# Causal attention on one core: heads in pairs on row halves, four query chunks in the column groups, PV two rounds at a time

**Profile.** One profiled execution on the slowest core, in us unless ns is written; L12 is line 12 of the kernel. 1 busy time (PEld: TensorE's weight loads), 2 busy tenths in 40 slices (PEclk: granted clock), 3 DMA queues, 4 the chain that ended last, 5 costly groups with the idle time before them and its releaser, 6 DMA issues. The chain is left out here.

```text
span 3058.6 us, 59817 instructions
## 1 busy us (share of the span) xinstructions
PE 2683.0 (88%) x17048; PEld 1981.6 (65%) x17048; DVE 1908.3 (62%) x3913; ACT 1524.8 (50%) x3397; POOL 466.0 (15%) x417
## 2 busy tenths in 40 slices
PE   6699999999999999957785677699999999999980
PEld 5555555555555555536663536588899999999970
DVE  5576666666666666636765373543357777777763
ACT  3256665666666666634443120232356777767750
POOL 0100000000000000006766254370000000000007
PEclk9789999999999999978896798599999999999995
DMA  4511111111111111010000201430126655666635
GB/s 157 157 22 23 22 22 22 22 25 27 23 22 22 22 22 22 11 54 14 14 7 6 27 0 38 163 112 14 58 90 200 204 197 190 194 199 205 195 123 153
DMA packets 147123, 237.08 MB, mean 78 GB/s; under 512 B 14184, under 2 KB 82808, under 8 KB 143760
## 3 DMA queue, kind: packets, MB, share of 16 engines
q1 hardware_dynamic: 125856, 204.27, 23.4%
q0 software_dynamic: 6144, 16.79, 1.7%
q10 hardware_dynamic: 14960, 14.42, 1.4%
HBM read 174.56 MB, written 49.81 MB: 73 GB/s over the span
## 5 line engine op out<-in xcount | busy, mean ns | idle before, releaser
L587 DVE TENSOR_REDUCE maxes<-ps_m 128x1 f32<-128x512 f32 (+3 forms) x1280 | 732.7, 601 | 384.3 <-PE ps_m L694 197.5
L651 ACT ACTIVATE probs<-ps_s 128x512 f32<-128x512 f32 (+1 forms) x1280 | 644.9, 549 | 447.3 <-PE ps_s L711 217.2
L711 PE MATMUL ps_s<-q_stack,k_stack 128*128 128x512 f32 (+1 forms) x1280 | 550.4, 434 | 4.8 <-ACT probs L651 4.6
L691 PE MATMUL ps_m<-k_stack,q_stack 96*128 96x512 f32 (+3 forms) x1280 | 513.9, 406 | 25.5 <-DMA k_stack<-q_k_hi 25.1
L711 PEld LDWEIGHTS ps_s<-q_stack,k_stack 128*128 128x128 f32 x1280 | 245.8, 192 | 295.8 <-ACT probs L651 254.6
L727 PE MATMUL ps_o<-probs,v_stack 128*32 128x512 f32 (+1 forms) x2560 | 339.2, 562 | 0.5 <-ACT probs L651 0.5
L1984 ACT ACTIVATE moe_silu<-ex_ps_g 128x256 f32<-128x256 f32 (+3 forms) x376 | 158.0, 420 | 317.9 <-PE ex_ps_u L142 188.1
L691 PEld LDWEIGHTS ps_m<-k_stack,q_stack 96*128 96x128 f32 x1280 | 253.6, 198 | 49.8 <-issue 25.3
L140 PE MATMUL ex_ps_y<-moe_dnh,moe_hh 128*128 128x256 f32 (+1 forms) x880 | 271.2, 308 | 0.0
L1934 DVE TENSOR_TENSOR moe_h<-moe_silu,ex_ps_u 128x256 f32<-128x256 f32 (+1 forms) x329 | 153.3, 466 | 157.0 <-ACT moe_silu L1984 153.6
L141 PE MATMUL ex_ps_y<-moe_dnl,moe_hh 128*128 128x256 f32 (+1 forms) x880 | 248.3, 282 | 0.0
(11 more groups left out here) (240 smaller groups left out, 5360.7 us busy)
## 6 DMA issues: line engine op xcount, KB each, us to landing
moe_up<-in_w_up SPq DMA_DIRECT2D x80, 768.0 KB, 6.8
moe_up<-in_w_up SPq DMA_DIRECT2D x40, 512.0 KB, 7.0
moe_dn<-in_w_down SPq DMA_DIRECT2D x40, 512.0 KB, 3.8
moe_dn<-in_w_down SPq DMA_DIRECT2D x40, 384.0 KB, 3.2
slots_in<-moe_zero SPq DMA_DIRECT2D x39, 256.0 KB, 2.1
moe_rows<-slots_in SPq DMA_DIRECT2D x39, 256.0 KB, 6.1
slots_out<-moe_y ACTq DMA_DIRECT2D x39, 256.0 KB, 6.9
q_k_hi<-qkh SPq DMA_DIRECT2D x8, 1024.0 KB, 4.2
```

Of the source, the lines that this page charges most:

```text
L587: dve.reduce_max(maxes[:, i, c:c + 1], ps_m[:, (u + x) % 3, 0:w], AX.X).then_inc(max_used, PER_MAX)
L651: act.activation(probs[:, t % (2 * TPC), q0:], ps_s[:, (u + t) % 3, q0:], ACT.Exp, scale=SCALE)\
L691: mm = pe.matmul(ps_m[:, (u + x) % 3, 0:w], q_st[u][0:MROW, i * P:(i + 1) * P], k_st[u][0:MROW, c * CT:c * CT + w], start=True, stop=not d ...
L711: mm = pe.matmul(out[:, q0:], k_st[u][:, kt * P:(kt + 1) * P], q_st[u][:, c * CT + q0:(c + 1) * CT], start=True, stop=diag < 0)
```

**Old kernel.**

- time, median of 3 runs: 3059.14 us (3057.69 to 3060.99)
- the profiled execution: 3060.48 us, span 3058.6 us
- busy in the span: TensorE 88%, its weight loads 65%, VectorE 62%, ScalarE 50%, GpSimd 15%
- TensorE busy in 40 slices: 6699999999999999957785677699999999999980
- VectorE busy in 40 slices: 5576666666666666636765373543357777777763
- ScalarE busy in 40 slices: 3256665666666666634443120232356777767750
- granted TensorE clock in 40 slices: 9789999999999999978896798599999999999995

**Computes.**

```python
b, s, d = x.shape                       # 2, 2048, 256
qkv = (x @ qkv_w + qkv_b).reshape(b, s, 3, h, hd)
q, k, v = (qkv[:, :, 0], qkv[:, :, 1], qkv[:, :, 2])
logits = jnp.einsum('bqhd,bkhd->bhqk', q, k)
causal_mask = jnp.triu(jnp.ones((s, s), bool), 1)
logits = jnp.where(causal_mask, -jnp.inf, logits) * scale
att = jax.nn.softmax(logits, axis=-1)
out = jnp.einsum('bhqk,bkhd->bqhd', att, v).reshape(b, s, d)
return out @ out_w + out_b
```

**Patch.**

- Two heads run together as a pair, so the pipeline has 16 pairs instead of 32 heads. One head's stack lies on partitions 0 to 63 and the other's on 64 to 127 (`home`), without rows of zeros between; the maxima of pair i take for each head the other half than the exponentials' scores of pair i-1.
- A pair has 20 rounds of four score tiles. In a round each column group works on one chunk of 512 queries: group g on chunk g of the first head, then on chunk 3-g of the second.
- PV is issued in odd rounds, for two rounds together. `probs` holds 16 tiles instead of 8, `ps_s` two instead of three, and `ps_o` two.
- The masking matmuls are gone. VectorE adds the mask in the operation that takes the maximum of a diagonal tile (`tensor_tensor_reduce`), and GpSimd sets the exponentials of future keys to zero (`affine_select`), once a round. Diagonal tiles start at the first column that has a key, in steps of 128.
- The maximum is turned once a head instead of once a chunk, and `sums` makes 4 matmul calls a head with 72 columns instead of 16 with 18.
- Loops over heads are unrolled in the program. The constants, the loads and the zeroing of the stacks are changed to fit.

New lines, with the removed ones (those of the listing above) left out:

```diff
+    c[:, C_MASK + CT - P:C_MASK + CT] = np.where(i[None, :] > i[:, None], MASKED, 0)
+    for side in range(2):
+        for chunk in range(4):
+            group = 3 - chunk if side else chunk
+            for j in range(HD + 1):
+                c[32 * group + j, C_SEL + (side * 4 + chunk) * SELW + j] = 1
...
+ROUNDS = 20
+PT = ROUNDS * TPC
+def tiles_of_round(r):
+    def of_group(g):
+        return (0, g, r, g) if r < TPC * (g + 1) else (1, 3 - g, r - TPC * (g + 1), g)
+    return sorted((of_group(g) for g in range(4)), key=lambda t: t[2] // TPC != t[1])
+SCORES = [t for r in range(ROUNDS) for t in tiles_of_round(r)]
+OF_HEAD = [x for x, t in enumerate(SCORES) if t[0] == 0], [x for x, t in enumerate(SCORES) if t[0] == 1]
+MAX_OF = {x: (side, *MAXES[n]) for side in range(2) for n, x in enumerate(OF_HEAD[side])}
+FIRST = [of[0] for of in OF_HEAD]
+END = [of[-1] + 1 for of in OF_HEAD]
+DIAGONALS = [x for x in range(PT) if MAX_OF[x][1] // TPC == MAX_OF[x][2]]
+assert len(SCORES) == PT and sorted(MAX_OF) == list(range(PT))
...
+SCORED = STACK + 2
+HALF = P // 2
...
+        q_st = [sb(f"q_stack{u}", [P, SEQ], FR) for u in range(SETS)]
+        k_st = [sb(f"k_stack{u}", [P, SEQ], FR) for u in range(SETS)]
+        v_st = [sb(f"v_stack{u}", [P, SEQ // P, 32]) for u in range(4)]
+        probs = sb("probs", [P, 4 * TPC, CT])
+        max_out = sb("max_out", [P, 2, CT])
+        maxes = sb("maxes", [P, 2, SEQ // P, 4])
+        mx = sb("mx", [P, 2, SEQ // P])
+        mh = sb("mh", [SEQ // P, 2, P], FR)
+        ml = sb("ml", [SEQ // P, 2, P], FR)
...
+        ps_s = pb("ps_s", [P, 2, CT])
+        ps_o = pb("ps_o", [P, 2, CT])
...
+        def home(i, side):
+            return i % SETS, HALF * ((i + side) % 2)
...
+                def drop_future_keys(p, r):
+                    tiles = [x for x in range(TPC * r, TPC * (r + 1)) if SCORES[x][2] // TPC == SCORES[x][1]]
+                    first, n = tiles[0], len(tiles)
+                    at, q0 = (p * PT + first) % (4 * TPC), SCORES[first][2] % TPC * P
+                    pool.wait_ge(p_ready, p * PT + tiles[-1] + 1 + START)
+                    diagonal = probs[:, at:at + n, q0:q0 + P]
+                    pool.affine_select(diagonal, diagonal, pattern=[[0, n], [1, P]], base=0, channel_multiplier=-1,
+                                       compare_op=ALU.is_ge, fill=0.0).then_inc(p_masked, 1)
+                for i in range(PAIRS + 1):
+                    for r in range(ROUNDS):
+                        if r in (2, 6) and i < PAIRS:
+                            stage_v(i, r // 4)
+                        if i:
+                            drop_future_keys(i - 1, r)
...
+                def maximum(i, x):
+                    side, t, c, w = MAX_OF[x]
+                    dve.wait_ge(max_ps, i * PT + x + 1 + START)
+                    scored, out = ps_m[:, (i * PT + x) % 3, 0:w], maxes[:, side, t, c:c + 1]
+                    if x in DIAGONALS:
+                        nth = DIAGONALS.index(x)
+                        if i or nth >= 2:
+                            earlier = (i if nth >= 2 else i - 1) * PT + DIAGONALS[nth - 2]
+                            dve.wait_ge(max_used, earlier + 1 + START)
+                        dve.tensor_tensor_reduce(max_out[:, nth % 2, 0:w], scored,
+                                                 g.const[:, C_MASK + CT - w:C_MASK + CT], 1.0, -3e38, ALU.add, ALU.max,
+                                                 out).then_inc(max_used, 1)
+                    else:
+                        dve.reduce_max(out, scored, AX.X).then_inc(max_used, 1)
+                def maximum_of_head(i, side):
+                    dve.wait_ge(max_used, i * PT + END[side] + START)
+                    if i:
+                        dve.wait_ge(m_turned, 2 * i + side - 1 + START)
+                    dve.reduce_max(mx[:, side, :], maxes[:, side, :, :], AX.X).then_inc(head_max, 1)
+                def low(i, side):
+                    dve.wait_ge(m_hi, 2 * i + side + 1 + START)
+                    dve.scalar_tensor_tensor(out=ml[:, side, :], in0=turned, scalar=-1.0, in1=mh[:, side, :].bitcast(F32),
                                              op0=ALU.mult, op1=ALU.subtract).then_inc(m_lo, 1)
...
+                def step(i):
+                    now, before, old = i < PAIRS, 0 < i, 1 < i
+                    for r in range(ROUNDS):
+                        for k in range(TPC):
+                            if now:
+                                maximum(i, r * TPC + k)
+                            if r == 0 and k == 0 and before:
+                                maximum_of_head(i - 1, 1)
+                            if r == 1 and k == 1 and before:
+                                low(i - 1, 1)
+                            if r == 4 and k == 1 and old:
+                                reciprocals(2 * (i - 2) + 1)
+                            if r == 4 and k == 3 and old:
+                                normalise(2 * (i - 2) + 1)
+                            if r == 16 and k == 0 and now:
+                                maximum_of_head(i, 0)
+                            if r == 17 and k == 1 and now:
+                                low(i, 0)
+                            if r == 0 and k == 1 and old:
+                                reciprocals(2 * (i - 2))
+                            if r == 0 and k == 2 and old:
+                                normalise(2 * (i - 2))
...
+                def exp(p, x):
+                    q0 = max(SCORES[x][2] - SCORES[x][1] * TPC, 0) * P
+                    n = p * PT + x
+                    act.wait_ge(s_ps, n + 1 + START)
+                    if n >= 4 * TPC and x % TPC == 0:
+                        act.wait_ge(pv_done, n // TPC - 3 + START)
+                    act.activation(probs[:, n % (4 * TPC), q0:], ps_s[:, n % 2, q0:], ACT.Exp, scale=SCALE)\
                        .then_inc(p_ready, 1)
...
+                def copy_o(p, side):
+                    n = 2 * p + side
+                    act.wait_ge(pv_done, p * ROUNDS + END[side] // TPC + START)
+                    if n >= 2:
+                        act.wait_ge(fin_ps, n - 1 + START)
+                    act.activation(o_sb[:, side, :], ps_o[:, side, :], ACT.Copy).then_inc(o_copied, 1)
+                def step(i):
+                    now, before, old = i < PAIRS, 0 < i, 1 < i
+                    for r in range(ROUNDS):
+                        for k in range(TPC):
+                            if before:
+                                exp(i - 1, r * TPC + k)
+                            if r == 1 and k == 0 and before:
+                                high(i - 1, 1)
+                            if r == 2 and k == 0 and old:
+                                copy_o(i - 2, 1)
+                            if r == 17 and k == 0 and now:
+                                high(i, 0)
+                            if r == 18 and k == 0 and before:
...
+                def scores_for_max(i, x):
+                    side, t, c, w = MAX_OF[x]
+                    u, at = home(i, side)
+                    if x == FIRST[side]:
+                        pe.wait_ge(stack_in[2 * (i % 2) + side], (i // 2 + 1) * LOADS + START)
+                    if i * PT + x >= 3:
+                        pe.wait_ge(max_used, i * PT + x - 2 + START)
+                    pe.matmul(ps_m[:, (i * PT + x) % 3, 0:w], q_st[u][at:at + STACK, t * P:(t + 1) * P],
+                              k_st[u][at:at + STACK, c * CT:c * CT + w], start=True, stop=True).then_inc(max_ps, 1)
...
+                    pe.transpose(turned, mx[:, side, :], g.const[:, C_IDENT:C_IDENT + P]).then_inc(m_turned, 1)
+                def scores(p, x):
+                    side, c, kt, _ = SCORES[x]
+                    q0 = max(kt - c * TPC, 0) * P
+                    u, at = home(p, side)
+                    n = p * PT + x
+                    if x == FIRST[side]:
+                        pe.wait_ge(mrow_in[side], (p + 1) * 32 + START)
+                    if n >= 2:
+                        pe.wait_ge(p_ready, n - 1 + START)
+                    pe.matmul(ps_s[:, n % 2, q0:], k_st[u][at:at + SCORED, kt * P:(kt + 1) * P],
+                              q_st[u][at:at + SCORED, c * CT + q0:(c + 1) * CT], start=True, stop=True).then_inc(s_ps, 1)
+                def times_v(p, r):
+                    pe.wait_ge(p_ready, p * PT + (r + 1) * TPC + START)
+                    pe.wait_ge(p_masked, p * ROUNDS + r + 1 + START)
+                    if r == 0:
+                        pe.wait_ge(v_in, 2 * p + 2 + START)
+                        pe.wait_ge(o_copied, max(2 * p - 1, 0) + START)
+                    if r == FIRST[1] // TPC:
+                        pe.wait_ge(o_copied, 2 * p + START)
+                    for x in range(r * TPC, (r + 1) * TPC):
+                        side, c, kt, group = SCORES[x]
+                        q0 = max(kt - c * TPC, 0) * P
```

(103 more changed lines are left out.)

257 lines of the change are left out of this document (54 added, 203 removed).

**Predicted.** TensorE was taken to bind the attention; at 58 to 62 us a pair, fifteen full steps (900 us) plus ends give about 1,000 us instead of 1,185, about 200 saved: 2,850 us, between 2,750 and 2,960.

**Effect.** The kernel now needs 5.6% more time.

The changed kernel takes 3232.46 us (median of 4, 3221.79 to 3238.04) against 3060.06 us (median of 4): slower by a ratio of 1.056 (95% interval 1.054 to 1.058). The profiled execution took 3238.04 us with a span of 3236.3 us. The attention, from the first score for a maximum to the last normalisation, went from 1,191 us (143.7 to 1,334.9) to 1,373 us (138.0 to 1,510.7), which is the whole of the difference; what follows it takes as long as before.

The account below looks back on a forecast made before the run.

Parts of the forecast that it names:

- The bound before: Attention of the kernel before: TensorE binds, serial, busy 298.75 of 300 us at clock 1.00, about 36 us a head.
- less work for TensorE from the sums and the masks: Attention, per pair: three quarters of the sums go, about 6 us, and 64 masking matmuls, estimated 6 us.
- Whether the two row halves overlap: Attention, per pair: without overlap TensorE needs some 58 us; with it about 40, and VectorE sets the pace at about 52.
- The sum: Attention, per pair without overlap: 160 tiles 35 us, 20 PV rounds 19, the rest 4; 58 to 62 us either way.
- the rival: Attention: gaps between half-height matmuls lower TensorE's clock towards half, 80 us or more a pair, near 3,200 us; slower 0.10.
- a block of two PV rounds: PV in the attention: 2 us, about what three buffered maxima cover, so the coupling costs little more.
- The step of maxima alone: First pipeline step of the attention, maxima only: takes 48 us.
- The last step: Last pipeline step of the attention, without maxima: takes about 50 us.

**Why the kernel became slower when it was forecast faster.**

**The main cause.** The forecast was 2,850 us, between 2,750 and 2,960, and the kernel took 3232 us, because TensorE's clock fell. The change packs each head's stack of 48 rows into half of TensorE's rows and drops the rows of zeros that used to fill the array (96 and 128 rows). With fewer rows at work, and with waits for ScalarE between the pairs of overlapped tiles, the clock that TensorE is granted in the attention falls from 1.00 to between 0.59 and 0.69, and the lower level falls above all on the PV blocks (0.57 within them on the mean, 0.74 between): PV was busy for 493.1 us after and 339.2 us before, with as many matmuls and a few columns less. Two changes of rows alone show that rows count. In the kernel before, with nothing but rows of zeros left out (66 and 68 rows instead of 96 and 128), the clock fell to between 0.75 and 0.95 from 300 to 1,200 us, with TensorE busy for nearly all of the time, and the kernel took 3303 us, 7.6% more. In the changed kernel, with an added and useless matmul a tile on the maxima's row half, 48 rows in it gave 3106 us at a clock of 0.85 to 0.89, and 64 rows 3049 us at 0.92 to 0.94.

**The bound before was read rightly.** The prediction had TensorE as the serial bound of the attention, at a full clock, and it was (busy for 298.75 of 300 us at 1.00; the attention lay at 143.7 to 1,334.9 us, not at 115 to 1,300, and was as long as the prediction said). It also had less work for TensorE from the sums and the masks, and that came: the sums were busy for 12.7 us from 600 to 900 us instead of 35.3, and the masking matmuls were gone. Whether the two row halves overlap it left open; a score for VectorE and one for ScalarE start within 10 ns of each other after the change. The Trainium skill, "TensorEngine Tiling (Array Packing)", Key Properties, says that different tiles of the array can run in parallel and that changing the tiling mode drains TensorE. The trace agrees on the first by these starts, and on the second as far as the time goes: where a full-height matmul was put between half-height ones, 0.43 us passed from start to start at full clock, against 0.24 us between like tiles.

**The step that failed is the clock.** The sum took every term at a granted clock of 1.00 and gave 58 to 62 us a pair; a lower clock stood only as the rival, at 3,200 us and a chance of one in ten. A pair has ten blocks, each of eight score tiles of either kind and two PV rounds. Between 300 and 1,200 us of the trace 13 of 108 blocks ran at full clock throughout, and they took 6.07 to 6.32 us, 6.15 on the mean (one of them is 657.93 to 664.01 us): some 61 us a pair, so the sum held where its premise did. With 294 exponentials in 300 us, a block takes 8.2 us on the mean, or 82 us a pair. The rival's outcome was the case, with 3,200 us forecast for it and 3,232 us measured. What the prediction lacked was a reason to give it weight: it gave the rows of zeros that the change drops no part in the clock, and the clock had been 1.00 with them.

**The mechanism of the rival was half of it.** It named gaps between half-height matmuls and no other cause, so it is in part luck that its time came out near. Time without work does count: with the maxima's scores issued twice, over the same number of rows, the clock rose to 0.85 to 0.89 and the kernel took 3094 us. But gaps alone do not explain the clock: with both kinds of scores on the same row half TensorE was busy for 294.76 of 300 us instead of 274.38, and the clock was 0.62 instead of 0.69 (3324 us); the kernel before with scores over 48 and 50 rows kept TensorE busy for 300.00 of 300 us at 0.50 (4331 us, part of it waits where full-height masks follow half-height scores). The Trainium skill, "TensorE: Matmul & The Clock Gate", What's actually happening, has a monitor set the clock by how busy TensorE has been. By that, a busy TensorE keeps its clock; these two traces do not show it, and here the measurement decides.

**Of the smaller terms one held and one was too small.** The prediction held that a block of two PV rounds costs little beyond its own time, as three buffered maxima cover it. With PV issued one round at a time the kernel took 3107 us, 125 us less, but at one level of the clock the order changed little. At full clock eight tiles and their PV took 5.94 us with one round at a time and 6.15 us with two; at the lower level they took 9.30 and 8.65 us. So the term held, and the 125 us go with what met the lower level: within PV the mean clock was 0.68 with one round at a time and 0.57 with two. The step of maxima alone took 44 us, near the forecast of 48. The last step, exponentials without maxima, was put at 50 us and took 85 us (1,417.8 to 1,503.2 us). Its clock was 0.60; how much of the 35 us is the clock was not shown.

**What stays open.** No run held the full clock without adding work that itself takes time. By 6.15 us a block, 160 blocks would take 984 us where 1,321 us passed from the first exponential to the last; an estimate for the change at full clock is therefore some 2,900 us, which would lie in the forecast range, and it was not shown. With all scores issued twice the clock was 0.95 to 0.97, but eight tiles took 7.5 us and the kernel 3150 us. How the rows, the time at work and the waits at changes of height combine was not measured: with a matmul of 128 rows added a tile, between half-height ones, the clock stayed at 0.62 to 0.67 and the kernel took 4027 us.

**What to carry to other kernels.**

Before packing small contractions into part of the array, read the granted clock of the stretch and ask what holds it there: rows of zeros that cost no time can be what keeps the clock up, and here the lower clock cost more than the packing gave back, above all in the matmuls that could not be packed. After such a change compare one kind of matmul that was not touched (here PV, 339.2 and 493.1 us); if it became slower, read the clock over it before looking for another cause. And look at which work falls to the lower level: the same PV in blocks of one round instead of two gave back 125 us, although at either level by itself the two orders took nearly the same time.

**What the runs showed of the hardware that was not expected.**

- Rows of zeros count for the clock: in the kernel before, 96 and 128 rows gave 1.00, 66 and 68 rows 0.75 to 0.95 (300 to 1,200 us), and 48 and 50 rows 0.50 (there with changes of height at the masks as well), with TensorE busy for all or nearly all of the time each time.
- Useless work can pay: the maxima's scores issued twice made the changed kernel 139 us faster (3094 us).
- Between half-height and full-height matmuls about 0.2 us were lost at full clock (0.43 us from start to start of 512 columns instead of 0.24); one full-height matmul added to each pair of half-height ones took the kernel to 4027 us.
- Adding the mask in the operation that takes the maximum cost VectorE little: 684 ns for 128x512 against 686 ns for the plain maximum in the same stretch, and 83 ns for the result's read-out.
